# New delays in the rough clock that orders TensorE's work, and a head without GpSimd's drain

## The diff under test

The constants of the rough clock change: a signal to another engine takes 300 instead of 100, a signal back to TensorE 140 instead of 100, a switch 96 instead of 100, an exponential occupies ScalarE for 1005 instead of 1010 and its result is there 110 later; a product with V takes 250 instead of 255; tiles of x count as landed 600 earlier, and the power of the norms that ScalarE does takes 1000. In the head an eviction of q or k goes to VectorE unless ScalarE's clock is the earlier. The first scores and the first product wait for the evictions of the banks that they write, where the first score had waited for all of the head's. ScalarE runs one exponential of two columns ahead of its program. GpSimd waits on a semaphore between the power and the product that reads it, where it had drained.

```diff
@@ -32,7 +32,7 @@
 COST = {"q": 216, "k": 216, "v": 56, "bound": 60, "hT": 60, "wo": 216, "ax": 62, "ffn": 216}
 
 
-SIGNAL, SWITCH, EXP = 100, 100, 1010
+SIGNAL, BACK, SWITCH, EXP, EXP_ENDS = 300, 140, 96, 1005, 110
 EVICT = {"q": 770, "k": 770, "v": 740, "bound": 450, "hT": 1050, "wo": 740, "ax": 360, "ffn": 740}
 TAKES = {"stats": 1750, "rstd": 500, "norm": 920, "route": 1000, "rexp": 300, "axw": 1050, "most": 750,
          "tb": 700, "bo": 2300, "bb": 2300, "blk": 1700, "xload": 6000, "xstore": 0, "xtail": 8000}
@@ -148,6 +148,8 @@
             end = self.clock[engine] + TURN_LANDS - TURN_TAKES
         else:
             takes = ACT_NORM if name == "norm" and engine == "scalar" else TAKES[name]
+            if name == "rstd" and norm_engine(*item[1:]) == "scalar":
+                takes = 1000
             end = max(self.clock[engine], self.clock["tensor"]) + takes
             self.clock[engine] = end
         self.done[item] = end
@@ -185,28 +187,28 @@
             self.order.append(("evict", (kind, at)))
             end = max(self.clock[by], self.clock["tensor"] + SIGNAL) + EVICT[kind]
             self.clock[by] = end
-            self.done[(kind,) + at] = end + SIGNAL
+            self.done[(kind,) + at] = end + BACK
             self.begun = None
 
     def score(self, n):
         self.add("score", n)
-        t = max(self.clock["tensor"], self.done.get(("exp", n - 2), 0) + SIGNAL)
+        t = max(self.clock["tensor"], self.done.get(("exp", n - 2), 0) + BACK)
         if not self.rowtiled:
             t += SWITCH
         self.rowtiled = True
         self.clock["tensor"] = t + 216
         self.clock["scalar"] = max(self.clock["scalar"], t + 216 + SIGNAL) + EXP
-        self.done[("exp", n)] = self.clock["scalar"]
+        self.done[("exp", n)] = self.clock["scalar"] + EXP_ENDS
 
     def pv(self, n):
         self.add("pv", n)
-        t = max(self.clock["tensor"], self.done[("exp", n)] + SIGNAL)
+        t = max(self.clock["tensor"], self.done[("exp", n)] + BACK)
         if n % 8 == 0 and n:
-            t = max(t, self.done[("sum", n // 8 - 1)] + SIGNAL)
+            t = max(t, self.done[("sum", n // 8 - 1)] + BACK)
         if not self.rowtiled:
             t += SWITCH
             self.rowtiled = True
-        self.clock["tensor"] = t + 255
+        self.clock["tensor"] = t + 250
         if n % 8 == 7:
             b = n // 8
             self.add("blk", b)
@@ -389,7 +391,11 @@
             for tile in self.todo:
                 if item in tile:
                     tile.remove(item)
-        by = "scalar" if item[0] == "hT" or item[0] in ("q", "k") and item[1:3] == (0, 0) else "vector"
+        by = "vector"
+        if item[0] == "hT":
+            by = "scalar"
+        elif item[0] in ("q", "k") and item[1:3] == (0, 0) and self.clock["scalar"] < self.clock["vector"]:
+            by = "scalar"
         self.begun = [item[0], item[1:], 0, by]
 
     def place_proj_small(self, proj):
@@ -493,11 +499,11 @@
 
     s.add("wset", 0, 0)
     for t in range(NT):
-        s.done[("landed", t)] = 9000 + 2100 * t
+        s.done[("landed", t)] = 8400 + 2100 * t
     s.todo = [norm_tile("xT", 0, t)[:3] + [("hT", t)] for t in range(NT)]
     s.drain(qkv_jobs(0, 0, by_group=True))
     s.add("wset", 0, 1)
-    s.head = dict(s.evicted)
+    s.head = {b: s.in_bank[b][0] for b in range(8)}
     s.banks = (0, 1)
     s.turn = 0
 
@@ -682,6 +688,7 @@
     rexp_done = sem("rexp_done")
 
     rstd_done = sem("rstd_done")
+    pow_done = sem("pow_done")
     norm_act = sem("norm_act")
     bo_done = sem("bo_done")
     bb_done = sem("bb_done")
@@ -807,10 +814,10 @@
             if name == "score":
                 (n,) = at
                 p, h, g, k = step_at(n)
-                if n == 0:
-
-                    w.wait_ge(job_vec, sch.head["vector"])
-                    w.wait_ge(job_act, sch.head["scalar"])
+                if n < 2:
+
+                    evicted(sch.head[2 + 2 * n])
+                    evicted(sch.head[3 + 2 * n])
 
                 if n >= 2:
                     w.wait_ge(exp_done, n - 1)
@@ -831,6 +838,9 @@
                 p, h, g, k = step_at(n)
                 w.wait_ge(exp_done, n + 1)
                 evicted(jobs[("v", p, h, k // 2)])
+                if n == 0:
+                    evicted(sch.head[6])
+                    evicted(sch.head[7])
                 if k == 0:
 
                     w.wait_ge(o_out, n // 8)
@@ -1099,6 +1109,7 @@
         q.dma_start(out=bkt[:, :], in_=hbkt).then_inc(d_const, 16)
         q.dma_start(out=arb[:, :], in_=hrb.to_broadcast([128, 8])).then_inc(d_const, 16)
         w.wait_ge(ones_done, 1)
+        q.activation(expw[:, 0:2], e2[:, :], AF.Exp, bias=0.0, scale=1.0)
         for name, at in order:
             if name == "score":
                 (n,) = at
@@ -1201,6 +1212,7 @@
 
     def gpsimd_program(q):
         w = Once(q)
+        powers = 0
         w.wait_ge(ones_done, 1)
         for name, at in order:
             if name == "wset":
@@ -1285,8 +1297,9 @@
                 if norm_engine(*at) == "vector":
                     q.tensor_tensor(rstd[:, i:i + 1], vare[:, i:i + 1], mhalf[:, :], OP.pow).then_inc(rstd_done, 1)
                     continue
-                q.tensor_tensor(rstd[:, i:i + 1], vare[:, i:i + 1], mhalf[:, :], OP.pow)
-                q.drain()
+                q.tensor_tensor(rstd[:, i:i + 1], vare[:, i:i + 1], mhalf[:, :], OP.pow).then_inc(pow_done, 1)
+                powers += 1
+                q.wait_ge(pow_done, powers)
                 q.tensor_scalar(vare[:, i:i + 1], mv[:, 2 * i:2 * i + 1], rstd[:, i:i + 1], -1.0, OP.mult,
                                 OP.mult).then_inc(rstd_done, 1)
             elif name == "bo":
```

## What the kernel has to compute

```python
x = x + attn_a(layernorm(x))   # 16 heads of 64, softmax over 2048 keys, q k v o of 1024 x 1024, biases, head mask
x = x + ffn(layernorm(x))      # x @ base_w.T + base_b + 2 * sum over e of w_e * lora_B[e](lora_A[e](x)), w: softmax of the top 2 of 8 experts
x = x + attn_b(layernorm(x))   # 16 heads, own weights, no biases
x = x + ffn(layernorm(x))
```

## Baseline

| what | before |
|---|---|
| time, median of 3 runs | 2646.65 us (2640.38 to 2783.42) |
| profiled execution | 2651.55 us |
| its span, slowest core (core 4) | 2650.0 us |
| spans of the 8 cores | 2620.3 to 2650.0 us |
| TensorE busy | 2436.5 us (92%) |
| ScalarE busy | 2213.0 us (84%) |
| VectorE busy | 1430.7 us (54%) |
| chain that ended last | TensorE 85%, issue 5%, ScalarE 5%, DMA 3% |

### Its profile

One profiled execution on the slowest core, in us unless ns is written; L12 is line 12 of the kernel. 1 busy time (PEld: TensorE's weight loads), 2 busy tenths in 40 slices (PEclk: granted clock), 3 DMA queues, 4 the chain that ended last, 5 costly groups with the idle time before them and its releaser, 6 DMA issues.

```text
span 2650.0 us, 118236 instructions; the slowest of 8 cores (2620.3 to 2650.0 us)
## 1 busy us (share of the span) xinstructions
PE 2436.5 (92%) x49681; PEld 1510.4 (57%) x49952; DVE 1430.7 (54%) x3294; ACT 2213.0 (84%) x2169; POOL 431.4 (16%) x519
## 2 busy tenths in 40 slices
PE   4998899999999999998999999999799999998797
PEld 2555555556666555665556665656466665665443
DVE  4444445444666665664555565555354555454376
ACT  5998899999888888888888888888788898888531
POOL 2011000001121221211212211121111111102233
PEclk9999999999999999999999999999999999999899
DMA  6143323111222342322143323232422222214544
GB/s 163 39 71 54 66 54 51 31 23 43 55 62 64 67 71 51 71 52 53 41 87 56 70 69 67 48 59 51 90 48 55 56 63 63 59 36 131 99 111 103
DMA packets 238586, 172.58 MB, mean 65 GB/s; under 512 B 203248, under 2 KB 203248, under 8 KB 238064
## 3 DMA queue, kind: packets, MB, share of 16 engines
q0 software_dynamic: 38944, 108.30, 16.4%
q1 hardware_dynamic: 198544, 56.69, 13.3%
q10 hardware_dynamic: 576, 0.02, 0.0%
HBM read 115.95 MB, written 33.55 MB: 56 GB/s over the span
## 4 chain that ended last, share of the span: by engine, by line
PE 85%; issue 5%; ACT 5%; DMA 3%; DVE 1%; DVEq 1%; SPq 0%; another core or an unknown queue 0%; POOLq 0%; ACTq 0%; POOL 0%
PE psO L845 18%; PE psF L881 17%; PE psB L824 12%; PE psF L877 9%; PE psA L824 9%; PE psF L900 7%; PE psF L916 6%; ACT s_pbuf L1113 4%; PE psF L909 1%; PE psF L922 1%; PE psA L826 1%; DMA s_tok<-x 1%; DMA s_x2T<-s_xns 1%; DMA s_aoT<-s_tok 0%; DMA s_tok<-s_xns 0%
## 5 line engine op out<-in xcount | busy, mean ns | idle before, releaser
L1113 ACT ACTIVATE s_pbuf<-psB,s_negb 128x1024 bf16<-128x1024 f32 x1024 | 1141.2, 1114 | 283.5 <-PE psO L845 260.8
L1113 ACT ACTIVATE s_pbuf<-psA,s_negb 128x1024 bf16<-128x1024 f32 x1024 | 1134.8, 1108 | 23.7 <-PE psA L826 23.3
L845 PE MATMUL psO<-s_vaug,s_pbuf 64*128 64x65 bf16 x32768 | 689.6, 191 | 20.8 <-issue 20.3
L845 PEld LDWEIGHTS psO<-s_vaug,s_pbuf 64*128 64x128 bf16 x32768 | 658.2, 95 | 47.2 <-issue 24.2
L881 PE MATMUL psF<-s_tok,s_wset 128*128 128x512 bf16 x2000 | 522.7, 384 | 17.5 <-issue 9.0
L824 PE MATMUL psB<-s_qt,s_kt 64*128 64x256 bf16 x2048 | 398.7, 275 | 54.1 <-ACT s_pbuf L1113 41.7
L824 PE MATMUL psA<-s_qt,s_kt 64*128 64x256 bf16 x2048 | 389.5, 270 | 31.6 <-ACT s_pbuf L1113 5.8
L826 PE MATMUL psB<-s_qt,s_kt 64*128 64x256 bf16 x2048 | 400.4, 276 | 1.0 <-issue 1.0
L826 PE MATMUL psA<-s_qt,s_kt 64*128 64x256 bf16 x2048 | 396.1, 274 | 2.1 <-issue 2.1
L824 PEld LDWEIGHTS psB<-s_qt,s_kt 64*128 64x128 bf16 x2048 | 116.0, 94 | 387.5 <-issue 363.8
L881 PEld LDWEIGHTS psF<-s_tok,s_wset 128*128 128x128 bf16 x2000 | 163.1, 98 | 243.1 <-issue 110.6
(11 more groups left out here) (176 smaller groups left out, 2162.4 us busy)
## 6 DMA issues: line engine op xcount, KB each, us to landing
s_xr<-x POOLq DMA_DIRECT2D x48, 512.0 KB, 5.8
mid<-s_xr POOLq DMA_DIRECT2D x32, 512.0 KB, 3.4
s_tok<-x SPq DMA_DIRECT2D x16, 512.0 KB, 19.0
s_xr<-mid POOLq DMA_DIRECT2D x16, 512.0 KB, 4.1
y<-s_xr POOLq DMA_DIRECT2D x16, 512.0 KB, 4.2
s_tok<-mid POOLq DMA_DIRECT2D x16, 512.0 KB, 7.2
y<-s_tok POOLq DMA_DIRECT2D x16, 512.0 KB, 3.5
s_wset<-wq_a POOLq DMA_DIRECT2D x16, 256.0 KB, 3.9
```

The costliest lines, as they stand in the source:

```text
L845: mm = q.matmul(psO[:, r * 512 + a * 65:r * 512 + (a + 1) * 65], pbuf[64 * r:64 * r + 64, o:o + 128], vaug[64 * r:64 * r + 64, v0 + hh * 6 ...
L1113: q.activation(pbuf[:, (n % RING) * 1024:(n % RING + 1) * 1024], psS[n % 2][:, :], AF.Exp, bias=negb[:, c % 4:c % 4 + 1], scale=0.125).the ...
```

## Measured

Faster: a run takes 0.55% less time than it did.

The changed kernel takes 2632.8 us (median of 10 runs, 2622.57 to 2855.5) against 2647.98 us before (10 runs beside it). The ratio is 0.9945 with a 95% interval of 0.9923 to 0.9966: 14.6 us off 2648, between 9 and 20. The medians are over all ten runs, while the ratio leaves out those in which the cores of one die ran at a lower clock and took some per cent longer.

The account below looks back on a forecast made before the run. TensorE was taken to bound the kernel, busy 595.1 of 630 us in the long stages. From 2646.65 us, 5 us for the loop and 3 us for the head were subtracted: about 2639 us, range 2615 to 2660.

Parts of the forecast that it names:

- The drain: Head: GpSimd's drain is part of 16.0 us of gaps over sixteen tiles, behind x's arrival for early tiles; no separate gain.
- The loop: Long stages: TensorE's waits for exponentials, 41.7 us in 74 waits, shrink by an eighth, 5 us; the pattern stays.
- Evictions and table load: Head: up to eight evictions leave ScalarE, half counted as moved, 2.8 us; with the table load, 3 us for the whole head.
- The table load: Head: ScalarE's table load of 1.3 us moves into idle time ahead of the first norm, behind x's arrival for early tiles.
- The rival: New order puts pieces ahead of unlanded transposes, waits like 8.2 us recur, evictions delay statistics: costs 20 us, 2667 us.

## Review

### Why the prediction was right in its total and wrong in where the time came from

The main cause of the gain is the one line that replaced GpSimd's drain by a wait on a semaphore. With that line alone in the kernel before, the kernel took 0.9931 of its time (0.9906 to 0.9956); with the whole change it took 0.9945 (0.9923 to 0.9966); with the whole change but the drain put back, 1.0014 (0.9992 to 1.0037). At the head the drain, behind the first tile's power, held GpSimd until its own loads of weights and v bias had landed, 13.1 us on core 4. That it waits for these loads was shown by issuing the load of the v bias later: the first gap then ended with the load of the weights, and a new gap of 8.51 us stood at the tile behind the moved load. ScalarE's first norm waited for it, and TensorE's first transpose waited for that norm. With the whole change the first norm starts at 10.5 us instead of 25.3 and the first exponential at 61.4 us instead of 72.8 (medians of the cores); 9.0 us of the latter are the drain's, both where it alone was removed (72.8 to 63.8) and where it alone was put back (61.4 to 70.4). Near the end the drain stood between exponentials once more: a gap of 7.38 us, 3.5 us of them idle time of ScalarE. Without it the last 70 exponentials took 99.9 us instead of 104.8 in the old order, and 102.7 instead of 117.3 in the new one.

- *Total and direction.* 2639 us was forecast, 8 us less than before, in a range of 2615 to 2660; it became 2632.8 us. The gain of 0.55%, 9 to 20 us by the interval, was more than forecast. That the total came as near as it did was luck: its largest term is not seen, and what brought the gain was put at nothing.
- *The drain.* This step failed. The prediction read "part of 16.0 us of gaps over sixteen tiles" and let them lie behind the arrival of x, with no microsecond of their own. The row gives a sum and a count, and the sum was not spread: one gap had 13.1 of the 16.0 us. Nor did it lie behind x: VectorE's statistics of the first tile had reached GpSimd at 8.9 us, when its power ran. The prediction counted sixteen tiles, those of the head, and left out the sixteen norms near the end.
- *The loop.* 5 us were expected from shorter waits of TensorE for exponentials. The waits for psB went from 41.7 us in 74 to 37.7 us in 76, and the new clock constants alone measured 0.9999 (0.9958 to 1.0039). That kernel still had the drain, as had the one with the drain put back, and in the new order the drain held two norms near the end instead of one; so neither gives the loop's worth. Two kernels without the drain can be compared: from the first exponential to the last it takes 2435.0 us with the drain's line alone and 2434.1 us with the whole change, and their times are 0.9931 and 0.9945 of before. So the 5 us are not seen; single executions in which the cores of one kernel differ by up to 30 us do not exclude them either. The prediction's reason for little change, that the quotas of filler are counted in matmul cost and not in the clock, fits the number of waits but was not tested, and near the end the order did change.
- *Evictions and table load.* These were the 3 us for the head. The first exponential came 2.4 us earlier both where the rest of the change was added to a kernel with the drain (72.8 to 70.4 us) and where it was added to one without (63.8 to 61.4). That term was sized about right, but it is not seen in the total: with the drain put back the kernel is no faster than before, as its last 70 exponentials take 12.5 us longer, and with the drain gone the whole change is no faster than the drain's line alone.
- *The table load* took 1.28 us and stood between GpSimd's product and the first norm, as the prediction had it; it now runs at 3.0 us. The Trainium skill ("ScalarE: Activation LUTs", section "What ACT_TABLE_LOAD costs") states about 1283 ns for the load, which the trace shows, and about 1380 ns of drain besides for a switch of sets; here the norm started 1.30 us after the load did (22.87 to 24.17 us), so no drain is seen behind this first load.
- *The rival.* Longer waits for transposes, with 20 us, did not come: the wait for aoT was 8.2 us before and 2.4 us after on the slowest cores.

So the term of 5 us for the loop is not seen, the drain, which had none, brought 12 to 25 us by its removal alone, and the sum stayed within the range.

In part it stays open how these add up. In the profiled executions the stretch between the first and the last exponential got 9.5 us shorter (2443.6 to 2434.1) and the stretch behind it 5.2 us longer (115.0 to 120.2). With the drain's line alone, where the order is that of before, they moved likewise (2435.0 and 121.6), so the new order is not needed for it. Of the 8.6 us that the first lost with that line alone, 4.9 us lie at the gap near the end; the other 3.7 us are a difference between medians of single executions. The second comes from the very end: from the end of GpSimd's last DMA issue to the end of the span it takes 2.7 to 2.9 us on every core of the kernels with the drain and 9.2 to 9.3 us on every core of the two without, and why is not shown. With the drain's line alone, 9.0 and 4.9 us less 6.5 us make 7.4 us, and the interval says 12 to 25 us; the rest was not located.

### What to carry to other kernels

A drain on an engine that also issues DMAs can be a wait for those DMAs; where only the instruction before it must be done, a semaphore of that instruction left a gap of 0.19 us here where the drain's was 13.1. Read a group's idle time together with its timeline before dividing it by the count: the one long gap is the one that may lie on the path, above all at the head, where every engine waits for the first tile. And follow the instruction to every place where the program runs it: this one also stood near the end. A part put back is priced in the order that it meets, as with the drain near the end, 4.9 us in one order and 14.6 us in the other.

### What the runs showed of the hardware that was not expected

At the head GpSimd's drain ended only when the loads that GpSimd itself had issued had landed: 0.2 to 0.3 us behind the last of them in both places tried, at 20.07 us (landing at 19.8), and at 36.42 us (landing at 36.2), and in the kernel before at 22.53 us (landing at 22.2). At nearly all later tiles of the head, with no load of its own under way, the gap between power and product was 0.17 us with the drain, the same as with the semaphore.

That is not all that a drain can cost. Near the end of the kernel before the gap was 7.38 us on each of the 8 cores, though on core 4 the last load of GpSimd had landed at 2452.5 us and the power ended at 2464.8 us. And in the two kernels without the drain the program's end took 9.2 to 9.3 us behind GpSimd's last DMA issue, against 2.7 to 2.9 us in the four with it, on every core. What GpSimd does in these times is not seen.
